# A fused expert / recurrent-cell / expert block: a four-step first group of keys and queries, respaced small instructions, and late gates for the first two expert chunks of a pass

## The diff under test

It cuts the 64 steps of a tile into five groups (4, 12, 16, 16, 16 steps) in place of four of 16. Of the values, those of the first group are copied at step 62 of the pass before (both sequences), those of the second at step 2. Small instructions of routing and of the cell's inputs get other slots; the output sum goes from slot 87 to slot 90, so the first down matmul of a pass now waits for it. For passes 2 to 16 the first two chunks' spread matmul is taken out of `up` and goes to slots 85 and 89, behind the chunk's SiLU, and `up` of chunk 0 waits for the transposed input alone.

```diff
-GRP = 16
-NGRP = STEPS // GRP
+STARTS = (0, 4, 16, 32, 48, STEPS)
+NGRP = len(STARTS) - 1
...
+def gates_later(p, e):
+    return 1 < p <= TILES and e < 2
+
+def later_gates_at(e):
+    return 85 + 4 * e
...
-STATS, AGGR, EPS = (22, 33), (25, 34), 37
-XN, BIASED, MAX, REPLACE, CHOSEN, PICKED = (41, 42), 50, (53, 54), (57, 58), 61, 62
-TOTAL, SCALED, INVERSE, WEIGHTS = 65, 66, 69, (70, 73)
+STATS, AGGR, EPS = (18, 33), (22, 34), 37
+XN, BIASED, MAX, REPLACE, CHOSEN, PICKED = (42, 46), 54, (57, 58), (61, 62), 65, 66
+TOTAL, SCALED, INVERSE, WEIGHTS = 69, 70, 73, (74, 78)
...
-ROUTE_PE, ROUTE_ACT = (42, 44, 73), (44, 48, 76)
+ROUTE_PE, ROUTE_ACT = (46, 48, 78), (48, 52, 80)
...
-X1_AT, OUT_AT = 86, 87
-INPUTS_DVE = (88, 89, 90, 94, 102, 105, 106, 107)
+X1_AT, OUT_AT = 86, 90
+INPUTS_DVE = (87, 89, 91, 94, 102, 105, 106, 110)
 INPUTS_PE = (94, 95, 97)
-INPUTS_ACT = (95, 97, 101, 104, 112, 116, 117, 120)
-PLACE_V = {GRP * r + GRP - 6 + 2 * b: (r + 1, b) for r in range(NGRP - 1) for b in range(B)}
+INPUTS_ACT = (95, 97, 101, 104, 108, 112, 116, 120)
+PLACE_V = {2: ((1, 0), (1, 1))} | {STARTS[r] - 6 + 2 * b: ((r, b),) for r in range(2, NGRP) for b in range(B)}
...
                             for s in range(4):
-                                steps = slice(GRP * r, GRP * r + GRP)
+                                steps = slice(STARTS[r], STARTS[r + 1])
...
             def up(p, e):
                 us, both, cols = us_of(p)
                 if e == 0:
-                    pe.wait_ge(ga, (p + 1) * GA)
+                    pe.wait_ge(ga, p * GA + 1 if gates_later(p, e) else (p + 1) * GA)
...
-                pe.matmul(to[:, cols], WU[:, e, :, :], XT[p % 2][:, both, :], start=True, stop=True)
-                pe.matmul(to[:, 256 + cols.start:256 + cols.stop], SEL[:, 2 * e:2 * e + 2, :],
-                          CT[p % 2][:, both, :], start=True, stop=True).then_inc(up_done, 1)
+                ins = pe.matmul(to[:, cols], WU[:, e, :, :], XT[p % 2][:, both, :], start=True, stop=True)
+                if not gates_later(p, e):
+                    ins = spread_gates(p, e)
+                ins.then_inc(up_done, 1)
+
+            def spread_gates(p, e):
+                us, both, cols = us_of(p)
+                return pe.matmul(up_ps[e % deep(p)][:, 256 + cols.start:256 + cols.stop], SEL[:, 2 * e:2 * e + 2, :],
+                                 CT[p % 2][:, both, :], start=True, stop=True)
+
+            def later_gates(p, e):
+                pe.wait_ge(ga, (p + 1) * GA)
+                pe.wait_ge(silu_done, p * EC + e + 1)
+                spread_gates(p, e).then_inc(later_gates_done, 1)
...
             def down(p, e):
                 pe.wait_ge(gated, p * EC + e + 1)
                 if e == 0:
+                    if there(p - 4):
+                        pe.wait_ge(out_ready, p - 3)
                     pe.matmul(acc_ps[:, 0:2 * D], IDENT[:], ZERO[:], start=True, stop=False)
...
                     if there(k - 1) and t in PLACE_V:
-                        place_v(k - 1, *PLACE_V[t])
-                    if there(k - 1) and there(k) and t in (STEPS - 3, STEPS - 2):
-                        place_v(k, 0, t - (STEPS - 3))
+                        for r, b in PLACE_V[t]:
+                            place_v(k - 1, r, b)
+                    if there(k - 1) and there(k) and t == STEPS - 2:
+                        for b in range(B):
+                            place_v(k, 0, b)
...
             def gate(p, e):
                 us, both, cols = us_of(p)
-                dve.wait_ge(silu_done, p * EC + e + 1)
+                if gates_later(p, e):
+                    dve.wait_ge(later_gates_done, 2 * (p - 2) + e + 1)
+                else:
+                    dve.wait_ge(silu_done, p * EC + e + 1)
```

More of the change, by code:

```diff
@@ L213, in macaron_program @@
         x_in = [sem("x_in0"), sem("x_in1")]
+        later_gates_done = sem("later_gates_done")
         stats_done = [sem("stats_done0"), sem("stats_done1")]
@@ L297, in iteration @@
                         if there(k - 1):
-                            sp.wait_ge(pq_done, (k - 1) * STEPS + GRP * (r + 1))
+                            sp.wait_ge(pq_done, (k - 1) * STEPS + STARTS[r + 1])
                         for rows_dram, dst, arrived, stored in ((key_rows, KB, kb_in[r], k_stored),
@@ L459, in background @@
                                 up(p, e)
+                        for e in range(2):
+                            if gates_later(p, e) and k == p - 1 and slot == later_gates_at(e):
+                                later_gates(p, e)
                         if (k, slot) == (shared_at(p)[0], shared_at(p)[1][0]):
@@ L803, in delta @@
             def delta(j, t, h):
-                if t % GRP == 0:
-                    dve.wait_ge(v_placed, 2 * (NGRP * j + t // GRP) + h + 1)
+                if t in STARTS:
+                    dve.wait_ge(v_placed, 2 * (NGRP * j + STARTS.index(t)) + h + 1)
                 dve.wait_ge(s_done, n_of(j, t, h))
@@ L822, in times_q @@
             def times_q(j, t):
-                if t % GRP == 0:
-                    dve.wait_ge(qb_in[t // GRP], 64 * (j + 1))
+                if t in STARTS:
+                    dve.wait_ge(qb_in[STARTS.index(t)], 64 * (j + 1))
                 if t % HALF == 0 and (not isinstance(j, int) or j >= 1):
```

## The computation

```python
def ffn(x):                                   # 64 experts, 8 chosen per token, F = 64
    shared = silu(x @ Ws_up) @ Ws_down
    aff = x @ centroids.T
    idx = top_k(aff + expert_biases, 8)
    w = sigmoid(aff[idx]); w = w / (w.sum() + 1e-8)       # gates, zero for the others
    h = silu(einsum('td,edf->etf', x, W_up))
    y = einsum('etf,efd->etd', h, W_down)
    return shared + einsum('etd,te->td', y, gates)

def cell(x):                                  # 8 heads of width 32, state S is 32 x 32 per head
    xp = silu(x @ W_in.T); k, v, q = proj(xp); beta = sigmoid(proj(xp) + b_beta)
    for t in range(1024):                     # one step after the other
        kn = k[t] / (norm(k[t]) + 1e-6)
        S = tanh(beta[t] * S + (v[t] - S @ kn) outer kn)
        out[t] = (S @ q[t]) * silu(S @ q[t])
    return out @ W_out.T

x = x + 0.5 * ffn(layernorm(x)); x = x + cell(layernorm(x)); x = x + 0.5 * ffn(layernorm(x))
```

## Baseline

| what | before |
|---|---|
| median of 3 runs | 1649.57 us |
| the profiled execution | 1647.74 us, span 1646.0 us |
| DVE (VectorE) busy | 1551.8 us, 94% |
| ACT (ScalarE) busy | 1517.2 us, 92% |
| PE (TensorE) busy | 1168.8 us, 71% |
| chain that ended last | DVE 67%, issue 13%, ACT 6%, PE 5%, DMA 4%, SyncE's queue 4% |

### One profiled run, no edit

How to read it: one execution, slowest core, us unless ns; L and a number is a source line. 1 busy time by engine, 2 the same in 40 slices (tenths; PEclk the granted TensorE clock), 3 DMA queues, 4 the chain that set the end, 5 groups by cost and what they waited for, 6 DMA issues and landing times.

```text
span 1646.0 us, 39322 instructions
## 1 busy us (share of the span) xinstructions
PE 1168.8 (71%) x7100; PEld 1015.3 (62%) x7100; DVE 1551.8 (94%) x14494; ACT 1517.2 (92%) x7119; POOL 50.3 (3%) x59
## 2 busy tenths in 40 slices
PE   6476677776667777667777766777766777767686
PEld 6365566665556666556666655666655666666576
DVE  4599999999999999999999999999999999999993
ACT  3599999999999999999999999999999999999992
POOL 0000000000000000000000000000000000000000
PEclk9687699999999999999999999999999999996797
DMA  5734518081450907246090633709054270815400
GB/s 128 151 65 98 120 36 183 5 176 41 97 122 21 199 5 159 58 87 132 10 209 6 142 74 69 151 7 196 22 124 94 53 167 3 191 27 120 99 3 3
DMA packets 78827, 150.27 MB, mean 91 GB/s; under 512 B 53040, under 2 KB 62192, under 8 KB 62192
## 3 DMA queue, kind: packets, MB, share of 16 engines
q1 hardware_dynamic: 78576, 147.77, 42.2%
HBM read 142.41 MB, written 5.31 MB: 90 GB/s over the span
## 4 chain that ended last, share of the span: by engine, by line
DVE 67%; issue 13%; ACT 6%; PE 5%; DMA 4%; SPq 4%; POOL 0%; POOLq 0%; DVEq 0%; ACTq 0%
DVE PR L808 16%; DVE UU L820 14%; DVE WT L814 13%; DVE HG L756 8%; DVE PQ L828 7%; DVE DEL L808 5%; DMA QB<-query_rows 3%; SPq L295 2%; ACT QS L566 2%; ACT SR L573 2%; ACT qs_ps L566 1%; SPq L306 1%; PE acc_ps L401 1%; PE up L385 1%; PE up L386 1%
## 5 line engine op out<-in xcount | busy, mean ns | idle before, releaser
L385 PE MATMUL up<-XT,WU 128*128 128x256 f32 (+1 forms) x1152 | 366.9, 402 | 407.4 <-DVE HG L756 401.9
L808 DVE CUSTOM_DVE_ANT_0 PR<-SR,KB 128x33 f32<-128x33 f32 x4096 | 612.7, 186 | 17.8 <-ACT KB L556 7.3
L566 ACT ACTIVATE qs_ps<-SR,BN 128x32 f32<-128x32 f32 x2048 | 575.6, 281 | 9.8
L573 ACT ACTIVATE SR<-UU 128x64 f32<-128x64 f32 x2048 | 515.3, 252 | 39.2 <-DVE UU L820 20.9
L566 ACT ACTIVATE QS<-SR,BN 128x32 f32<-128x32 f32 x2048 | 532.4, 308 | 0.0
L385 PEld LDWEIGHTS up<-XT,WU 128*128 128x128 f32 x1152 | 183.1, 200 | 482.7 <-DVE HG L756 475.6
L814 DVE TENSOR_TENSOR WT<-KB,DEL 128x64 f32<-128x64 f32 x2048 | 439.4, 215 | 8.5 <-issue 0.2
L828 DVE TENSOR_TENSOR PQ<-SR,QB 128x128 f32<-128x128 f32 x1024 | 381.1, 372 | 4.6 <-DMA QB<-query_rows 4.2
L401 PE MATMUL acc_ps<-WD,HG 128*128 128x128 f32 x2048 | 341.8, 283 | 10.0 <-DVE HG L756 8.7
L401 PEld LDWEIGHTS acc_ps<-WD,HG 128*128 128x128 f32 x2048 | 319.0, 198 | 38.4 <-DVE HG L756 16.5
L808 DVE DVE_READ_ACCUMULATOR2_ANT DEL<- 128x1 f32 x4096 | 328.7, 80 | 0.6 <-issue 0.2
(11 more groups left out here) (95 smaller groups left out, 528.6 us busy)
## 6 DMA issues: line engine op xcount, KB each, us to landing
KB<-key_rows SPq DMA_DIRECT2D x256, 264.0 KB, 14.3
QB<-query_rows SPq DMA_DIRECT2D x256, 256.0 KB, 17.5
key_rows<-KT SPq DMA_DIRECT2D x64, 33.0 KB, 2.5
WU<-in_w_up SPq DMA_DIRECT2D x4, 512.0 KB, 6.8
WD<-in_w_down SPq DMA_DIRECT2D x4, 512.0 KB, 7.5
query_rows<-QT SPq DMA_DIRECT2D x64, 32.0 KB, 2.0
XA<-in_x SPq DMA_DIRECT2D x32, 32.0 KB, 2.1
out_y<-OT SPq DMA_DIRECT2D x32, 32.0 KB, 1.9
```

The costliest lines, as they stand in the source:

```text
L385: pe.matmul(to[:, cols], WU[:, e, :, :], XT[p % 2][:, both, :], start=True, stop=True)
L566: ins = act.activation(QS[h][:, hh, :], SR[:, (t - 1) % RING, g, 0:N], ACT.Identity, scale=beta[:, hh, h, t:t + 1])
L573: act.activation(SR[:, t % RING, g_of(h), 0:N], UU[:, g_of(h), :], ACT.Tanh).then_inc(s_done, 1)
L808: ins = dve.tensor_tensor_reduce(PR[:, g, :], SR[:, (t - 1) % RING, g, :], KB[:, t, g, :], 1.0, 0.0, ALU.mult, ALU.add, DEL[:, g:g + 1])
```

## Timing with the edit

The kernel needs nearly the same time, 0.46% less.

The changed kernel took 1642.81 us (median of 5 runs, 1640.47 to 1643.08) against 1649.57 us: a ratio of 0.9954, 95% interval 0.9939 to 0.9968, so it is faster by some 0.46% (a ratio of means; the medians lie 6.8 us apart). The profiled execution took 1640.47 us; that of before took 1647.74 us.

A forecast was written before the change was run, and what follows sets the result against it. The prediction took VectorE's own work to set the time, with ScalarE close behind. It set 12 to 13 us won against 10 to 11 lost and forecast 1647.5 us, range 1637 to 1658.

The forecast's parts named there:

- the respacing: Spreading ScalarE's copies and the gates' inputs over other steps may win 2 us more.
- the turns: At each of 15 turns between passes VectorE's idle time shrinks by 0.4 us, 6 us won.
- the opening: At the first pass, a first group a quarter as large shortens VectorE's waits for keys and queries: 4 to 5 us won.
- the change can only win where VectorE sits idle, and moving small instructions between steps leaves their sum as it is: VectorE, busy 59.66 of 60 us in a plain stretch, can gain only from idle time, at the first pass and turns.
- The copies: Two more ScalarE copies per pass, 0.25 us each, now two in one step; half shows, 4 us lost over 16 passes.
- The queue behind the late output sum: Chunk 1's gate product waits for a spread matmul queued behind clearing and down matmuls: 0.5 us, 13 times, 6.5 us lost.

## Review

### Why the prediction was right, and where its sum was wrong

I had forecast 1647.5 us, within 1637 to 1658, from gains of 12 to 13 us and losses of 10 to 11. The kernel took 1642.81 us. The time lay in the range, but that is owed in part to a range 21 us wide: the sum was wrong in one large term, the respacing, which was 8 us too small, and in a smaller one the other way, the turns, 3 us too large.

**The main cause.** The kernel became faster by respacing its small instructions, and lost most of that again to the late gates. Three parts, taken in this order, make up the 6.8 us. The small first group (4 steps in place of 16) won 3.9 us: alone it took the kernel from 1649.59 to 1645.67 us. Respacing the small instructions won 10.2 us: with the group and the respacing, but no late gates, the kernel took 1635.47 us. The late gates of the first two chunks (their spread matmuls issued behind the SiLU), together with the late output sum, lost 7.3 us: 1635.47 to 1642.81 us. In the two profiled executions the respacing and the late gates cancel in the later tiles (96.98 us a tile before, 96.96 after), so that the gain seems to come from the opening alone; only the runs with one part each show that two large terms stand behind that nought.

**The step that failed: "the change can only win where VectorE sits idle, and moving small instructions between steps leaves their sum as it is".** I took this from VectorE's busy time of 59.66 of 60 us in a plain stretch, and gave the respacing 2 us; it won 10.2. Between the profiled executions without it and with it VectorE's busy time fell by 4.8 us, with the same 14494 instructions, and its idle time by 6.2 us. So the sum did not stay as it was, and there was idle time in a place where I had not looked.

First the sum. The busy share does not show that there is room. VectorE's records overlap, and a start is not where the next instruction could have started. A step has two halves, one per sequence. The outer product of a half needs the sum of the products just before it, and starts some 0.11 to 0.13 us after that sum's record begins, while an instruction that does not need it starts with it. A small instruction put between the two takes the empty time first. A centring (the instruction that subtracts the mean and scales, for the layer norm) has a record of 0.34 us. Moved one slot on, out of that place, it made its step 0.125 us longer (1.465 to 1.590 us). In the kernel before, the two centrings stood in the second half of step 20 and the first half of step 21; the change puts them into the first halves of steps 21 and 23. Step 20 fell from 1.78 to 1.53 us, step 21 went from 1.45 to 1.47 and step 23 from 1.42 to 1.46 us. The instruction that scales the keys went from a second half to a first one too: step 53 gave 0.33 us, step 55 took 0.19.

The Trainium skill, "Perfetto Trace Analysis", section "DVE / Act Engine Instruction (TENSOR_ADD, Activation, etc)", says that a record runs from the start in the ALUs to the acknowledged write, while the next instruction may prefetch already when the execution ends. This trace agrees: the product with the queries has a record of 0.37 us, and the next instruction starts 0.21 us after it.

The Trainium skill, "VectorE: DVE Perf Modes", section "The DRAIN you can't avoid", says of a semaphore after each of eight copies in a row that it "costs nothing extra here". Carried over to a short instruction that waits for the one just before, which that section does not time, it would leave the centring's slot without effect. Here such a pair costs some 0.12 us more than an independent one, so for that case the measurement decides. Whether the signal or the write takes the 0.12 us, no run here shows.

**ScalarE's part of the same step.** I counted ScalarE as merely close behind, and looked for VectorE's idle time at the first pass and at the turns alone. In the kernel before it stood at step 59 of the later tiles too. There VectorE waited for ScalarE's tanh of the state, in each of tiles 2 to 13 for some 0.23 us, a part of the 6.1 us of such waits in that trace, which my sum had left out:

```profile
DVE PR L808 <- ACT SR L573: 6.1, 21, 0.7
826.27 0.19 DVE L808 CUSTOM_DVE_ANT_0 PR<-SR,KB 128x33 f32<-128x33 f32 x1 [0.24 <-ACT SR L573]
```

Two tanh of the cell's inputs stood side by side in step 58 and held that tanh back. The change puts them into steps 56 and 58, and the wait at step 59 is gone. With the pair put back, step 59 went from 1.46 to 1.72 us, some 4 us over 16 tiles, and the ratio to the kernel before from 0.9915 to 0.9952. One tanh in a step leaves no such wait; what it costs otherwise was not measured.

Of the 0.73 us by which the respacing shortened a tile (97.16 to 96.43 us), step 59 has 0.26, the steps of the centrings 0.22 and those of the scaled keys 0.12. Only the tanh pair and one centring were moved by themselves. The other moves are read from the length of their steps, and 0.13 us lies in steps that no run took apart.

**The opening, 4 to 5 us: right.** With the group alone the first step of tile 2 came 3.98 us sooner. The shape was another than I had said. The first step came only 2.25 us sooner, not 4. From the first store to the last issue of the first keys SyncE took 7.3 us with a group of 16 steps and with one of 4 alike (8.5 us in the profiled execution of the changed kernel). Only the time from there to ScalarE's first copy fell, from 5.7 to 2.8 us, and the stores began 0.65 us later in that execution. The queries gave the rest: the second steps of tiles 0 and 1 waited 2.25 and 1.04 us less for them. Some 1.6 us of this was lost again at steps 3 and 5 of tile 0 and step 3 of tile 1, where the second group and its copies held the step up.

**The turns (from one pass to the next), 0.4 us at 15: twice too much.** Step 62 became 0.18 us shorter, steps 0 and 1 together 0.03 us; about 0.2 us a turn, 3 us.

**What the sum left out: the group and the later keys hang together.** The scaled keys move from slot 107 to 110, two steps later. With the groups of 16 steps back and the rest of the change in place the kernel took 1683.62 us, 40.8 us more. Step 62 took 3.66 in place of 1.54 us, as ScalarE's copies waited there for the keys. I treated the two as separate terms. The forecast did not suffer, as the change made both.

**The copies, 4 us: right.** Step 3, behind the two copies of step 2, is 0.21 us longer, 3.4 us over 16 tiles.

**The queue behind the late output sum, 6.5 us: right.** Clearing, down and spread matmuls followed the output sum, and the gate product of chunk 1 waited 0.48 us in 12 passes (I had counted 13), with step 46 at 2.08 in place of 1.52 us. With the output sum three slots earlier alone the kernel took 1636.59 us, 6.2 us less; with the spread matmul back in `up` alone 1635.47 us, 7.3 us less. Either end of the dependence undoes it, so it is lost time and no slack of ScalarE's takes it up.

### What to carry to other kernels

An engine that is 99% busy in a profile can still have room: look for an instruction that waits for the one just before it on the same engine, and put independent work between the two, one small instruction to a place, and not two beside each other. Compare the length of single steps over many passes, not the sum of a pass, since a pass that takes the same time can hide a gain and a loss of half a microsecond each. Add up the small waits of a profile too: 21 waits of an engine for its partner made 6.1 us here. And when work is put later, follow the in-order queue of every engine that waits for it: here a sum moved by three slots put three matmul groups ahead of a product that another part of the same change had just made to depend on that queue.

### What was not expected of the hardware

On VectorE the outer product starts 0.11 to 0.13 us after the record of the sum that it needs begins (that record is 0.08 us long); an instruction that does not need it starts at the same time as it. So the same centring costs 0.12 us in one slot and 0.26 us in the next.

SyncE's issues before the first turn of the kernel after (start, length, DMA):

```profile
48.71 2.64 SPq L306 DMA_DIRECT2D key_rows<-KT  x4
51.40 2.59 SPq L306 DMA_DIRECT2D query_rows<-QT  x4
54.03 3.14 SPq L317 DMA_DIRECT2D KB<-key_rows  x4
57.21 1.81 SPq L317 DMA_DIRECT2D QB<-query_rows  x4
59.06 1.81 SPq L317 DMA_DIRECT2D KB<-key_rows  x4
60.92 2.09 SPq L317 DMA_DIRECT2D QB<-query_rows  x4
63.05 1.82 SPq L317 DMA_DIRECT2D KB<-key_rows  x4
```

Four loads with 64, 198 or 264 KB each took 1.81 to 1.82 us to issue here. Two groups took longer: 2.09 us with 192 KB each, and 3.14 us for the first keys (66 KB each), one load of which took 1.57 us where the others took 0.42 to 0.60; why, no run shows. The first keys took 1.99 us to issue in the kernel before, with 264 KB each, and 2.00 us with the group alone, with 66 KB. So the size of the group does not shorten the issue. Here 8.46 us pass from the first store to the end of the issue of the first keys (7.31 us in those two kernels), and a smaller group shortens only the transfer behind it.
